# Another order of operations in the epilogue of a windowed-attention and linear-attention kernel

## The diff under test

Orders in the epilogue alone, on three engines. On TensorE the first layers of the first part come ahead of the transpose of the second part, both groups of first layers come ahead of the seventh image's first final product, that product moves behind `c_fc2(c)`, `c_kv(c)` moves ahead of `c_fc2(late)`, and 8 and 4 filler matmuls (`keep_clock`, 128 columns, bf16) are added. On ScalarE the first part's high part `c_yn(early)` moves ahead of the SiLU of the whole half's second block. On VectorE the second part's low part `c_o(late)` and its residual sum `c_y1(late)` go one place up, the seventh image's `d_mT` one place down, and the second layer's sums are interleaved otherwise.

```diff
 # TensorE, epilogue
                 c_back(early)
                 d_mT(loop, -1)
-                c_back(late)
+                keep_clock(8)
                 c_fc1(early, 0)
                 c_fc1(early, 1)
-                d_final(loop, -1, 0, p_d)
+                c_back(late)
+                keep_clock(4)
                 c_fc1(late, 0)
                 c_fc1(late, 1)
                 c_fc2(c)
+                d_final(loop, -1, 0, p_d)
                 c_fc2(early)
+                c_kv(c)
                 c_fc2(late)
-                c_kv(c)
                 c_kv(early)
                 c_kv(late)
                 d_final(loop, -1, 1, p_d)
 # ScalarE, epilogue
                 c_silu(c, 0)
+                c_yn(early)
                 c_silu(c, 1)
-                c_yn(early)
                 c_yn(late)
 # VectorE, epilogue
                 c_aggregate(early)
+                c_o(late)
                 c_yn(c)
-                c_o(late)
                 d_bT(loop, -1)
+                c_y1(late)
                 c_norm(early)
-                c_y1(late)
                 c_stats(late)
                 c_aggregate(late)
                 c_yn(early)
                 c_norm(late)
+                c_yn(late)
                 d_mT(loop, -1)
-                c_yn(late)
                 hidden_low(early, 0)
                 hidden_low(early, 1)
                 hidden_low(late, 0)
+                c_y2(c)
                 hidden_low(late, 1)
-                c_y2(c)
                 c_y2(early)
+                c_kv(c)
                 c_y2(late)
-                c_kv(c)
```

## The computation

```python
# layer 0, on windows of 8 x 8 tokens, 8 heads
normed = layernorm(win, ln1_g, ln1_b)
q, k, v = split(normed @ in_w.T + in_b)
attn = softmax(q @ k.T / sqrt(dh))
win = win + (attn @ v) @ out_w.T + out_b
h = layernorm(y, ln2_g, ln2_b)
y = y + silu(h @ fc1_w.T + fc1_b) @ fc2_w.T + fc2_b
# layer 1, on the N = 1024 tokens of an image
q, k, v = wq x + bq, wk x + bk, wv x + bv
out = wo ((q k / N) v) + bo + x      # no softmax
```

## Where the time went without the edit

| | before |
|---|---|
| median of 3 runs | 338.09 us |
| the profiled execution's own time | 338.72 us |
| its span in the profile | 336.9 us |
| TensorE busy, share of the span | 319.2 us, 95% |
| VectorE busy | 273.5 us, 81% |
| ScalarE busy | 238.5 us, 71% |
| GpSimd busy | 165.5 us, 49% |
| mean granted TensorE clock | 0.989 of full speed |

### One profiled run, no edit

How to read it: one execution, slowest core, us unless ns; L and a number is a source line. 1 busy time by engine, 2 the same in 40 slices (tenths; PEclk the granted TensorE clock), 3 DMA queues, 4 the chain that set the end, 5 groups by cost and what they waited for, 6 DMA issues and landing times.

```text
span 336.9 us, 9735 instructions
## 1 busy us (share of the span) xinstructions
PE 319.2 (95%) x3442; PEld 269.1 (80%) x3442; DVE 273.5 (81%) x851; ACT 238.5 (71%) x446; POOL 165.5 (49%) x177
## 2 busy tenths in 40 slices
PE   6979898999999999999999999999999999999695
PEld 6868777878887888878888888878888888878484
DVE  4586798988798987988798987988698987878662
ACT  5366487777959588776959688776959688775452
POOL 6604755637346354737446363646436363643511
PEclk9979999999999999999999999999999999999989
DMA  4333022131503123130413124130413123120002
GB/s 140 70 92 104 3 62 64 43 89 25 140 27 87 42 70 120 40 87 24 133 38 80 47 65 126 31 99 18 116 58 79 51 56 103 27 68 3 0 33 94
DMA packets 31887, 22.36 MB, mean 66 GB/s; under 512 B 22432, under 2 KB 23776, under 8 KB 31840
## 3 DMA queue, kind: packets, MB, share of 16 engines
q1 hardware_dynamic: 31744, 21.62, 23.6%
q10 hardware_dynamic: 96, 0.13, 0.2%
HBM read 4.95 MB, written 4.19 MB: 27 GB/s over the span
## 4 chain that ended last, share of the span: by engine, by line
PE 80%; issue 2%; ACT 1%; DVE 1%; DVEq 0%; ACTq 0%
PE p_c L655 16%; PE p_scoreT L784 13%; PE p_attn L803 11%; PE p_x L655 9%; PE p_scoreT L788 4%; PE p_x L734 4%; PE p_c L864 4%; PE p_x L756 3%; PE p_c L838 2%; PE p_c L819 2%; PE p_c L832 2%; PE p_x L703 2%; PE p_x L712 2%; PE p_scoreT L655 2%; PE p_x L878 1%
## 5 line engine op out<-in xcount | busy, mean ns | idle before, releaser
L1223 ACT ACTIVATE probs<-p_scoreT 128x512 f32<-128x512 f32 x64 | 37.8, 590 | 43.3 <-PE p_scoreT L788 42.4
L549 POOL TENSOR_TENSOR hid_l<-hid,hid_h 128x512 fp32r<-128x512 f32 x30 | 40.0, 1346 | 39.6 <-ACT hid_h L1258 33.6
L1514 DVE TENSOR_REDUCE row_max<-p_x 128x8 f32<-128x512 f32 x64 | 43.2, 683 | 8.4 <-PE p_x L756 8.4
L803 PEld LDWEIGHTS p_attn<-vd,probs 128*64 128x64 f32 x1024 | 36.2, 139 | 13.1 <-issue 9.5
L803 PE MATMUL p_attn<-vd,probs 128*64 128x34 f32 x1024 | 45.6, 245 | 0.1
L784 PE MATMUL p_scoreT<-qd_h,kd_h 128*128 128x256 f32 x128 | 39.7, 310 | 0.7 <-issue 0.7
L520 POOL TENSOR_SCALAR x_res<-x_in,out_b 128x256 f32<-128x256 f32 x28 | 25.7, 928 | 29.0 <-issue 29.0
L531 POOL TENSOR_SCALAR rstd<-mv 128x4 f32<-128x4 f32 (+1 forms) x33 | 7.5, 228 | 61.1 <-DVE mv L1455 61.1
L533 POOL TENSOR_TENSOR rstd<-rstd,minus_half 128x4 f32<-128x4 f32 (+1 forms) x33 | 35.3, 1070 | 2.8
L784 PE MATMUL p_scoreT<-qd_l,kd_h 128*128 128x256 f32 x128 | 36.2, 282 | 0.0
L784 PE MATMUL p_scoreT<-qd_h,kd_l 128*128 128x256 f32 x128 | 36.0, 281 | 0.0
(11 more groups left out here) (247 smaller groups left out, 882.5 us busy)
## 6 DMA issues: line engine op xcount, KB each, us to landing
qd_l<-q_l SPq DMA_DIRECT2D x64, 64.0 KB, 2.0
vd<-v_tok SPq DMA_DIRECT2D x64, 64.0 KB, 2.2
qd_h<-q_h SPq DMA_DIRECT2D x62, 64.0 KB, 2.0
out<-out_sb SPq DMA_DIRECT2D x15, 256.0 KB, 2.6
x_in<-in_x SPq DMA_DIRECT2D x14, 256.0 KB, 3.0
x_first<-in_x SPq DMA_DIRECT2D x2, 256.0 KB, 2.7
fc_rows<-in_L_conv_fc_w SPq DMA_DIRECT2D x2, 128.0 KB, 2.5
out<-out_sb SPq DMA_DIRECT2D x2, 128.0 KB, 2.2
```

The source lines that it names most:

```text
L549: pool.tensor_tensor(hid_l[:, t], hid[:, t], hid_h[:, t].bitcast(F32), ALU.subtract).then_inc(hid_low[t], 1)
L803: last = pe.matmul(p_attn[64 * win:64 * win + 64, 2 * VB * j:2 * VB * (j + 1)], probs[:, p % 2, win, j, :], vd[:, h.par, 2 * p + win, :, : ...
L1223: act.activation(probs[:, p % 2], p_scoreT[:].rearrange("row (win j q) -> row win j q", win=2, j=QUADS), ACT.Exp, scale=SCORE_SCALE).then_ ...
L1514: dve.tensor_reduce(row_max[:, p].rearrange("row (j a) -> row j a", a=2), score(p).rearrange("row j (a k) -> row j a k", a=2), AXIS_X, ALU.max
```

## Measured

Change in run time: -0.47%.

The changed kernel takes 336.62 us (median of 20 runs, 335.26 to 337.74) against 338.44 us for the kernel before, run beside it. The ratio is 0.9953, 95% interval 0.9936 to 0.9971: 1.6 us less, between 1.0 and 2.2.

A forecast was written before the change was run, and what follows sets the result against it. The epilogue's chain of waits through VectorE and ScalarE into TensorE was taken as the bound. Clock 1.6 us and residual sum 0.4, other reordering gains mostly eaten, sum 2.0 us: kvT from 328.61 to about 326.6; 336.1 us, range 335.0 to 337.8.

The forecast's parts named there:

- keeping the clock up: Epilogue, second part's first layers: twelve matmuls taking 3.37 us would take 1.8 at full clock; 1.6 us back.
- the reordering on top of it: Epilogue orders on three engines: own gain mostly eaten by TensorE waiting for VectorE; sum 2.0 us with the clock's 1.6.
- fillers in the gap: TensorE in the epilogue: extra matmuls in the idle gap, so the clock should hold; part of the 1.6 us.
- ScalarE's high part: First part's high part, before the whole half's second SiLU: about 0.9 us earlier than 317.48, its layers at about 317.4 us.
- The residual sum up: Second part's residual sum taken up on VectorE: saves some 0.4 us of the second part's chain.
- The gap of 0.8 us ahead of the second part's layers: TensorE: second part's transpose waits behind the first part's layers, leaving a gap of about 0.8 us, a cost.
- m on VectorE: VectorE makes m later, just ahead of the hidden layer's low parts; TensorE waits there, eating most of the reordering's own gain.

## Looking back

### Why the prediction was right, and which of its steps were not

**The whole.** It forecast 336.1 us in a range of 335.0 to 337.8 and "within 1%"; measured were 336.62 us and a ratio of 0.9953. Its sum was 2.0 us, and the epilogue's stretch from the whole half's transpose to the kvT matmuls became 1.86 us shorter (17.58 to 15.72). That the total held is in part luck, because two of its terms missed in opposite directions: keeping the clock up, booked at 1.6 us, gave 0.90 by itself, and the reordering on top of it, booked at 0.4, gave 0.96.

**The main cause.** TensorE's first layers of the second part wait for a low part that is the end of a path through four engines: residual sum on VectorE, one over the standard deviation on GpSimd, normalisation on VectorE, transpose on TensorE, high part on ScalarE, low part on VectorE. The change shortens that path, so that the layers start 8.43 us behind the whole half's transpose (318.29 - 309.86) and not 11.19 us (322.15 - 310.96, there with a final product in front of them, now moved behind). TensorE's order does not do it alone: TensorE's order and fillers without the other engines' moves brought 0.15 us of the 1.86. The full change with ScalarE's move undone (the first part's high part behind the SiLU of the whole half's second block again) lost 0.89 of it, with m (the seventh image's 128 x 128 matrix) put back ahead of the low part on VectorE 0.81. What ScalarE's and VectorE's moves give without TensorE's was not measured.

**The clock, mis-sized.** The prediction expected 1.6 us back from a clock that stays up: twelve matmuls in 3.37 us, at a granted clock of 0.66 over 318 to 322 us, after 1.98 us of idle time. The cause of the slow matmuls is right. Half a microsecond at a time, the trace before shows 1.00 up to 319.0, 0.74 over the next half, 0.50 (1.2 GHz) from 319.5 to 322.5, and then the rise, under matmuls that follow each other without a pause. The Trainium skill, page "TensorE: Matmul & The Clock Gate", section "What's actually happening", says that the throttled state is the default and that activity releases it; the trace agrees, with 1.98 us of idle time ahead of the 0.50 and steady matmuls ahead of the rise. But what the clock gives back by itself is 0.90 us: with 28 fillers in the gap of the kernel before and nothing else, the clock stayed at 1.00 and the stretch took 16.68 us. The rest was hidden behind another wait: the first final product of the seventh image then waited for m, with TensorE idle for 0.57 us. It starts 0.85 us behind the matmul before it (319.88 - 319.03), where 0.12 us is the spacing of its neighbours; these 0.73 us and the 0.90 make up the 1.6. The step that failed is taking the slow matmuls' excess as a gain, without asking when the next operand in TensorE's order would be there.

**The fillers, not needed in this trace.** The prediction counted on "fillers in the gap" (extra matmuls that keep TensorE busy). Without the 8 and 4 added ones the changed kernel had the same stretch, 15.73 us, at a clock of 1.00 over idle times of 0.51 and 1.02 us, and 336.75 us in all. In two more variants idle times of 1.24 us (TensorE's order and fillers alone) and 1.63 us (m put back) stood at a clock of 1.00 too. So the shorter idle time was enough in these traces.

**ScalarE's high part: the right way, mis-sized.** The first part's high part was said to come 0.9 us earlier, once it stood ahead of the SiLU of the whole half's second block. It came 1.56 us earlier against the whole half's transpose (from 317.48 - 310.96 = 6.52 us to 314.82 - 309.86 = 4.96), and the first part's layers began at 5.95 us, not at the 6.44 that the forecast of 317.4 us means. ScalarE's move gives 1.14 of the 1.56: with it alone undone the high part starts at 6.10 us. With TensorE's moves alone it stays at 6.52, so the other 0.42 come from VectorE's.

**The residual sum up: the right way, a step left out.** Some 0.4 us were forecast for the second part's chain from moving its residual sum up on VectorE. Its mean and variance are there 0.63 us sooner (316.25 - 310.96 = 5.29 us, now 314.52 - 309.86 = 4.66), and with TensorE's order alone changed they stay at 5.29, so it is VectorE's order that gives them. But 0.58 us are there ahead of the residual sum already. The low part of the second part's attention output (`o_l`), which the change moves up as well and the forecast did not count, starts at 1.70 us instead of 2.28, and the projection that reads it at 2.20 instead of 2.79. No run moved the two apart.

**The gap of 0.8 us ahead of the second part's layers: the size right, and it needs no queue.** The prediction had it follow from the second part's transpose, now behind the first part's layers. It is 0.80 us in the trace, because only 4 fillers stand between that transpose and the layers that need its high and low part. The transpose itself does not wait for the first part's layers: they have all started by 316.48 us at a spacing of 0.12, and it starts at 316.82, 0.05 us behind the end of the normalisation on VectorE (316.04 + 0.73 = 316.77).

**m on VectorE, wrong.** The prediction had VectorE make m later, just ahead of the hidden layer's low parts, and TensorE wait for VectorE there and lose most of what the reordering gains. In the changed kernel m's copy starts at 318.37 us, when GpSimd is almost done (its stretch ends at 318.49), takes 0.23 us, and m is complete at 318.92, while its product begins only at 320.48. For the hidden layer's low parts TensorE does not wait either: from 318.29 us to the end of the second layers it starts one matmul after the other. In the kernel before, the same copy began (319.19) in the middle of GpSimd's subtraction, took 1.11 us, and stood ahead of the second part's low part. So moving m down was a gain, 0.81 us of it, where the prediction booked a cost.

**A small loss that it did not name.** In the changed kernel TensorE ends the second part's second layer at 323.67 us, has only the first part's k and v to make meanwhile (323.49 to 324.10), and starts the second part's k and v at 324.24, when the sum `y_last` is there (0.48 us on VectorE from 323.70). With all k and v products behind the second layers, as in the kernel before with 28 fillers and the final product moved, that sum runs beside the whole half's k and v, and nothing waits: from the start of the whole half's second layer to kvT it takes 6.10 us (323.56 to 329.66). In the changed kernel it is 6.50 us (319.08 to 325.58). With TensorE's order of the change, and ScalarE's and VectorE's of before as in the run of 6.10, it is 6.50 as well (321.93 to 328.43). So it is TensorE's order that costs 0.4 us, by all these rows show because the whole half's k and v stand ahead of the second part's layer; no run moved these alone.

### What to carry to other kernels

Before booking a slow stretch as a gain, look for the next operand that the engine's order waits for and when it is made: here 0.73 of the clock's apparent 1.6 us lay behind it. Where a wait is the end of a path over several engines, moving one engine's order only renames it (waits of 0.95 and 1.24 us where TensorE's alone was moved), and so does leaving one step where it was (1.63 us with m still ahead of the low part); move the path's steps on every engine, and put side work such as m behind the last of them. Look in the timeline for one instruction that takes several times its usual time: it can be a meeting with another engine, which an order can avoid.

### What was not expected of the hardware

Two VectorE instructions with all operands in SBUF, the copy `m_h` and the subtraction `m_l`, were held up beside GpSimd's subtraction `hid_l`, until one of GpSimd's instructions ended. Before, GpSimd's two `hid_l` ran from 317.71 to 320.21 us; `m_h`, begun at 319.19, ended at 320.30 (1.11 us for 0.23). In the three variants that keep VectorE's order of before it took 1.11 or 1.12 us too. With m put back ahead of the second part's low part in the changed kernel, GpSimd's ran from 318.05 to 320.56; the first ended at 319.34 and `m_h` at 319.41, the second ended at 320.56 and `m_l`, begun at 319.45, at 320.70 (1.25 us for 0.29). VectorE's `yn_l`, with one operand in PSUM, took 0.42 us inside GpSimd's stretch (317.89) and outside it (320.54) in the kernel before. The Trainium skill, page "GPSIMD Engine Reference", section "8. Key points", says that GpSimd shares its SBUF interfaces with VectorE and that instructions in a two-port mode or with two SBUF inputs contend; `m_l` has two such inputs, and the trace agrees. That the stall lasts until the instruction under way has ended is what these rows suggest, from three meetings. In the changed kernel `m_h` overlaps the last 0.12 us of GpSimd's stretch (318.37 to 318.49) and takes its usual 0.23 us, so the ends that the trace gives for GpSimd are rough to about that, or so short a meeting costs nothing.

VectorE is not always the one that is held. Its widening copy `max_wide`, from SBUF to SBUF too, meets a pair of `hid_l` instructions in other steps of the changed kernel. At 182.47 us it started 0.02 us ahead of the second of them and took its usual 0.43 us, and GpSimd's instruction took 1.53 us (182.49 to 184.02) instead of 1.28. At 220.63 it started 0.01 us behind the second of them (220.62 to 221.91) and took 1.57 us itself. The one that starts first seems to go through and the other to be held, by these two meetings; no run tested it.

The mean granted clock over a span was 0.989 (median of 47 runs) before and 0.995 (20 runs) after, and 35 of the 47 against 1 of the 20 stood at 0.990 or below. So it is not the profiled execution alone that had a lower clock before. In its trace two stretches make up the loss, 16 to 24 us (0.79) and 319 to 323 us; where in each of the other runs the clock fell was not looked at.
